# Attention sweep with runs of four heads instead of two, value parts added inside the sums

## The edit

A run takes all four heads: 8 runs, 256 steps with eight sides each. The high and low parts of a value go into the same PSUM columns by two matmuls with the same weights: 66 columns each for `sel`, 132 (four heads x 33) each for the mask. Masks are made for two tiles in one operation, five pairs ahead of the sweep, in a ring of seven pairs; `sel` and `side` are twice as large and have two and three places. Sides are shared out anew between VectorE and ScalarE. VectorE makes the mask last in a step. The diff, cut to its core (the loads of `left`, the sync engine's order and index names are left out):

```diff
--- before.py
+++ after.py
@@ -33,13 +33,12 @@
 WT = 8
 WB = WT * P
 ST = 2
-HP = 2
-PAIRS = H // HP
 ADJ_RING = 3
-MASKS_BEFORE = 33
-MASK_RING = MASKS_BEFORE + 35
+PAIRS_BEFORE = 5
+SEL_RING = 2
+SIDE_RING = 3
+MASK_RING = PAIRS_BEFORE + SEL_RING
...
     def load(self, sp, T):
-        u = T % ADJ_RING
+        u, w, t = T % ADJ_RING, T * ST // self.NT, T * ST % self.NT
         if T >= ADJ_RING:
             sp.wait_ge(self.mask_ready, T - ADJ_RING + 1)
-        sp.dma_start(self.adjr[:, u, :], self.adj_w[T // self.NT, :, T % self.NT, :]).then_inc(self.adj_in[u], 16)
+        sp.dma_start(self.adjr[:, u, :, :], self.adj_w[w, :, t:t + ST, :]).then_inc(self.adj_in[u], 16)
     def make(self, dve, T, mask, ident):
-        w, t, u = T // self.NT, T % self.NT, T % ADJ_RING
+        w, t, u = T * ST // self.NT, T * ST % self.NT, T % ADJ_RING
         dve.wait_ge(self.adj_in[u], 16 * (T // ADJ_RING + 1))
         if w * WT <= t < (w + 1) * WT:
-            diag = self.adjr[:, u, (t - w * WT) * P:(t - w * WT + 1) * P]
-            self.nc.vector.tensor_tensor(diag, diag, ident, ALU.add).then_inc(self.diag_done, 1)
-            self.diagonals += 1
+            for i in range(ST):
+                block = t + i - w * WT
+                diag = self.adjr[:, u, i, block * P:(block + 1) * P]
+                self.nc.vector.tensor_tensor(diag, diag, ident, ALU.add).then_inc(self.diag_done, 1)
+                self.diagonals += 1
             dve.wait_ge(self.diag_done, self.diagonals)
-        self.nc.vector.tensor_scalar(mask, self.adjr[:, u, :], 0.0, float(ONE),
+        self.nc.vector.tensor_scalar(mask[:, T % MASK_RING, :, :], self.adjr[:, u, :, :], 0.0, float(ONE),
                                      ALU.is_gt, ALU.mult).then_inc(self.mask_ready, 1)
...
+            def pairs_at_values(b):
+                first = 2
+                left = PAIRS_BEFORE - first
                 return range(first + b * left // NB, first + (b + 1) * left // NB)
             def parts(b, g, part):
-                return vals[:, b * TB:(b + 1) * TB, :, 1 - g, part, 0:D].rearrange("p t h d -> p h t d")
+                return vals[:, b * TB:(b + 1) * TB, :, part, 1 - g, 0:D].rearrange("p t h d -> p h t d")
...
-def sides_on_vector(k, last_window):
-    both = last_window or k in BOTH_STEPS
-    return tuple(hh * ST + ST - 1 for hh in range(HP)) if both else ((HP - 1) * ST + ST - 1,)
-BOTH_STEPS = (1, 3, 5, 7, 10, 12, 14, 17, 19, 21, 23, 26, 28, 30)
-SIDE_RING = 3
-SEL_RING = 3
-TAKE_AT = 2
-SUM_AT = (5, 6, 7, 8)
-ROWS_AT = (9, 13, 18)
-TANH_AT, SQUARE_AT = 11, 16
+TAKE_AT = 1
+SUM_AT = (3, 4, 5, 6, 7, 8)
+ROWS_AT = (10, 14, 19)
+TANH_AT, SQUARE_AT = 12, 17
+LEFT_AT = (2, 9, 15, 21)
+def sides_on_vector(w, k, last_window, no_mask):
+    if no_mask:
+        count = 4
+    elif w > 0 and k == TAKE_AT:
+        count = 5
+    elif w > 0 and (k in SUM_AT or k in ROWS_AT):
+        count = 2
+    else:
+        count = 3
+    return tuple(range(H * ST - count, H * ST))
 def attention_sweep(nc, N, masks, mask, vals, bias, left_t, att_d, square, right, scale01, ident):
@@ -515,25 +494,25 @@
     NT = N // P
     NW = N // WB
     STEPS = NT // ST
-    RUNS = NW * PAIRS
-    TOTAL = RUNS * STEPS
-    HC = 4 * DV
-    COLS = HP * HC + HP * 2 * DV
+    TOTAL = NW * STEPS
+    HC = 2 * DV
+    WHOLE = H * HC
+    COLS = WHOLE + H * DV
...
-        side = s.sb("side", [P, SIDE_RING, HP, ST, WB], I8)
-        sel = s.sb("sel", [P, SEL_RING, HP, ST, WB], U8)
...
-                def take_sums(run):
-                    if run > 0:
-                        act.wait_ge(summed, run)
-                    if run >= PAIRS and run % PAIRS == 0:
-                        act.wait_ge(reduced, run // PAIRS)
-                    for t in range(WT):
-                        act.wait_ge(block_done, run * WT + t + 1)
-                        nc.scalar.activation(sums[:, t, :], ps[:, t, 0:COLS], ACT.Copy).then_inc(taken, 1)
+                def take_block(w, t):
+                    act.wait_ge(block_done, w * WT + t + 1)
+                    nc.scalar.activation(sums[:, t, :], ps[:, t, 0:COLS], ACT.Copy).then_inc(taken, 1)
+                def may_take(w):
+                    if w > 0:
+                        act.wait_ge(reduced, w)
...
-                for run, w, pair, k, step in steps():
+                for w, k, step in steps():
                     if step >= SIDE_RING:
                         act.wait_ge(sel_ready, step - SIDE_RING + 1)
-                    if k == 0:
-                        act.wait_ge(left_in[run % 2], 16 * (run // 2 + 1))
-                    for j in range(HP * ST):
-                        if j not in sides_on_vector(k, w == NW - 1):
-                            hh, t = j // ST, k * ST + j % ST
-                            h = pair * HP + hh
-                            op = nc.scalar.activation(side[:, step % SIDE_RING, hh, j % ST, :], left[:, run % 2, hh, :],
-                                                      ACT.Sign, bias=right[:, t, h:h + 1])
-                    op.then_inc(side_act, 1)
-                    if run > 0 and k == TAKE_AT:
-                        take_sums(run - 1)
-                    if w > 0 and pair == 0 and k == TANH_AT:
+                    mine = [j for j in range(H * ST) if j not in own_sides(step)]
+                    takes = list(range(WT)) if w > 0 and k == TAKE_AT else []
+                    if takes:
+                        may_take(w - 1)
+                    for j in mine:
+                        h, i = j // ST, j % ST
+                        if k == 0 and i == 0:
+                            act.wait_ge(left_in[w % 2][h], 16 * (w // 2 + 1))
+                        op = nc.scalar.activation(side[:, step % SIDE_RING, h, i, :], left[:, w % 2, h, :],
+                                                  ACT.Sign, bias=right[:, k * ST + i, h:h + 1])
+                        if j == mine[-1]:
+                            op.then_inc(side_act, 1)
+                        for t in takes[:3]:
+                            take_block(w - 1, t)
+                        takes = takes[3:]
...
-                def put_together(run, stage):
-                    w, pair = run // PAIRS, run % PAIRS
-                    link = Chain(dve, chain_dve, run * OPS + (0, 1, 4, 6)[stage])
-                    heads = slice(pair * HP, (pair + 1) * HP)
-                    rows = [scale01[:, w * WT:(w + 1) * WT, g, heads].unsqueeze(3).to_broadcast([P, WT, HP, DV])
+                sides_made = 0
+                OPS = 5
+                def put_together(w, stage):
+                    link = Chain(dve, chain_dve, w * OPS + min(stage, OPS))
+                    rows = [scale01[:, w * WT:(w + 1) * WT, g, :].unsqueeze(3).to_broadcast([P, WT, H, DV])
                             for g in range(2)]
-                    below, above = by_head[:, :, :, 0, 0, :], whole[:, :, :, 0, :]
+                    below, above = chosen[:, :, :, 0, :], whole
                     if stage == 0:
-                        dve.wait_ge(taken, (run + 1) * WT)
-                        link(nc.vector.tensor_tensor(all_parts[:, :, :, 0, :], all_parts[:, :, :, 0, :],
-                                                     all_parts[:, :, :, 1, :], ALU.add))
+                        dve.wait_ge(taken, (w + 1) * WT)
+                        link(nc.vector.tensor_tensor(above, above, chosen[:, :, :, 1, :], ALU.subtract))
                     if stage == 1:
-                        link(nc.vector.tensor_tensor(above, above, by_head[:, :, :, 1, 0, :], ALU.subtract))
                         link(nc.vector.tensor_tensor(above, above, rows[0], ALU.mult))
+                    if stage == 2:
                         link(nc.vector.tensor_tensor(below, below, rows[1], ALU.mult))
-                    if stage == 2:
+                    if stage == 3:
                         link(nc.vector.tensor_tensor(above, above, below, ALU.add))
+                    if stage == 4:
                         link(nc.vector.reciprocal(rec[:, :, :], above[:, :, :, D]))
-                    if stage == 3:
-                        if pair == 0 and w > 0:
+                    if stage == 5:
+                        if w > 0:
                             dve.wait_ge(att_out, 16 * w)
-                        out = att[:, :, pair * HP * D:(pair + 1) * HP * D].rearrange("p t (h d) -> p t h d", h=HP)
+                        out = att[:, :, :].rearrange("p t (h d) -> p t h d", h=H)
                         nc.vector.tensor_tensor(out, above[:, :, :, 0:D],
-                                                rec[:, :, :].unsqueeze(3).to_broadcast([P, WT, HP, D]),
+                                                rec[:, :, :].unsqueeze(3).to_broadcast([P, WT, H, D]),
                                                 ALU.mult).then_inc(summed, 1)
...
-                def work_out_sides(run, k, step):
-                    nonlocal own_sides
-                    if k == 0:
```

(141 more changed lines are left out.)

57 lines of the change are left out of this document (21 added, 36 removed).

## The computation

```python
h = (x_tan @ W.T).reshape(n, H, D)                       # n = 8192, H = 4, D = 32
e_l = jnp.einsum('nhd,hd->nh', h, a_l)
e_r = jnp.einsum('nhd,hd->nh', h, a_r)
logits = leaky_relu(e_l[:, None, :] + e_r[None, :, :], negative_slope=0.2)
mask = (adj + jnp.eye(n) > 0)[:, :, None]
attn = jax.nn.softmax(jnp.where(mask, logits, -1e30), axis=1)
out = jnp.einsum('ijh,jhd->ihd', attn, h).reshape(n, -1)
```

## The kernel as it stood

| | us |
|---|---|
| time before, median of 3 runs | 2620.86 (2612.21 to 2643.47) |
| profiled execution, span of the slowest core | 2622.8 |
| spans of the 8 cores | 2576.9 to 2622.8 |
| PE busy | 2254.4 (86%), 28207 matmuls and as many weight loads |
| VectorE (DVE) busy | 2285.9 (87%) |
| ScalarE (ACT) busy | 1843.7 (70%) |
| 400 to 700 us, in the sweep | PE 274.89, DVE 286.93, ACT 270.14 of 300 |
| 40 to 160 us, ahead of the sweep | PE 56.87, DVE 94.57, ACT 42.53 of 120 |

### One profiled run, no edit

The page is one execution under the profiler, slowest core; times in us unless marked ns, Lnnn a source line. Parts: engine busy times, 40 slices in busy tenths (PEclk is TensorE's granted clock), DMA queues, the critical chain, the costliest instruction groups (busy, mean ns, idle before and its releaser), DMA issues. The chain is left out here.

```text
span 2622.8 us, 65713 instructions; the slowest of 8 cores (2576.9 to 2622.8 us)
## 1 busy us (share of the span) xinstructions
PE 2254.4 (86%) x28207; PEld 1957.4 (75%) x28207; DVE 2285.9 (87%) x3596; ACT 1843.7 (70%) x2614; POOL 320.9 (12%) x343
## 2 busy tenths in 40 slices
PE   3539899899999998898898898893789999969999
PEld 2439889889898898898898898893656666644565
DVE  5779999999999999999899899995789999975355
ACT  1359899898898898898898886683556666643111
POOL 0000000000000000000000000000357777730000
PEclk9869999999999999999999999997589999989988
DMA  5446555565565665665655655403100000039400
GB/s 163 154 133 186 178 185 177 186 186 170 187 193 162 188 192 162 186 186 165 183 182 172 182 176 164 128 2 108 38 1 1 1 1 1 1 100 316 162 5 5
DMA packets 114605, 345.44 MB, mean 132 GB/s; under 512 B 11253, under 2 KB 21493, under 8 KB 114058
## 3 DMA queue, kind: packets, MB, share of 16 engines
q1 hardware_dynamic: 109946, 336.18, 41.8%
q10 hardware_dynamic: 4368, 5.06, 0.7%
HBM read 336.35 MB, written 4.85 MB: 130 GB/s over the span
## 5 line engine op out<-in xcount | busy, mean ns | idle before, releaser
L632 ACT ACTIVATE att_side<-att_left,gat_right 128x1024 int8<-128x1024 f32 x1276 | 1352.4, 1139 | 192.1 <-DVE att_sel L721 179.5
L740 PE MATMUL att_ps_v<-gat_vals,att_sel 128*128 128x132 f16 x16384 | 1155.5, 223 | 203.5 <-DVE att_sel L721 195.6
L740 PEld LDWEIGHTS att_ps_v<-gat_vals,att_sel 128*128 128x128 fp8e4 x16384 | 1006.8, 98 | 240.6 <-DVE att_sel L721 226.8
L748 PE MATMUL att_ps_v<-gat_vals,gat_mask 128*128 128x132 f16 x8192 | 707.1, 221 | 0.0
L721 DVE TENSOR_TENSOR att_sel<-att_side,gat_mask 128x1024 uint32<-128x1024 uint32 x512 | 627.1, 1225 | 19.4 <-ACT att_side L632 2.9
L705 DVE TENSOR_SCALAR att_side<-att_left,att_neg_right 128x1024 uint8<-128x1024 f32 x772 | 554.8, 747 | 10.1 <-DMA att_left<-left_t 10.1
L748 PEld LDWEIGHTS att_ps_v<-gat_vals,gat_mask 128*128 128x128 fp8e4 x8192 | 543.1, 97 | 0.0
L130 DVE TENSOR_SCALAR gat_mask<-gat_adjr 128x1024 uint8<-128x1024 f32 x512 | 351.7, 687 | 52.8 <-DMA gat_adjr<-in_adj_w_dram 50.6
L873 POOL MEMSET ssm_ident<- 128x128 f32 x1 | 0.2, 204 | 1806.3 <-POOLq L573 1806.3
L1255 DVE SCALAR_TENSOR_TENSOR scan_cv<-scan_raw,ssm_cw,scan_cv 128x512 f32<-128x512 f32 x144 | 149.2, 1036 | 10.8 <-ACT scan_raw L1173 8.9
L1653 ACT ACTIVATE gnn_th<-gnn_ps_h 128x512 f32<-128x512 f32 (+1 forms) x48 | 28.6, 595 | 120.3 <-PE gnn_ps_h L1858 120.3
(11 more groups left out here) (287 smaller groups left out, 2417.0 us busy)
## 6 DMA issues: line engine op xcount, KB each, us to landing
gat_adjr<-in_adj_w_dram SPq DMA_DIRECT2D x512, 512.0 KB, 3.8
gnn_adjr<-in_adj_own_dram SPq DMA_DIRECT2D x16, 2048.0 KB, 17.5
att_left<-left_t SPq DMA_DIRECT2D x16, 1024.0 KB, 9.8
att_d<-att_att SPq DMA_DIRECT2D x8, 512.0 KB, 6.2
gnn_w<-in_w_t_dram SPq DMA_DIRECT2D x2, 1364.0 KB
gnn_w<-in_w_t_dram SPq DMA_DIRECT2D x2, 512.0 KB
out_dram<-gnn_xo SPq DMA_DIRECT2D x2, 256.0 KB, 2.3
gnn_w<-in_w_t_dram SPq DMA_DIRECT2D x1, 340.0 KB
```

Source lines behind the costliest of these rows:

```text
L632: op = nc.scalar.activation(side[:, step % SIDE_RING, hh, j % ST, :], left[:, run % 2, hh, :], ACT.Sign, bias=right[:, t, h:h + 1])
L740: nc.tensor.matmul(ps[:, b, hh * HC:(hh + 1) * HC], sel[:, step % SEL_RING, hh, i, b * P:(b + 1) * P].bitcast(F8), vals[:, k * ST + i, pai ...
L748: return nc.tensor.matmul(ps[:, b, HP * HC:COLS].rearrange("p (h x) -> p h x", h=HP), masks.place(mask, w * NT + t).squeeze(1)[:, b * P:(b ...
```

## A guess before measuring

The prediction took VectorE to set the sweep's pace, with TensorE and ScalarE just below: 2621 - 140 (VectorE's relief) + 30 (waits) = 2511, say 2515 us, range 2475 to 2780; faster by over 2% had 0.58.

## Measured

New time over old: 1.0153, so slower.

The kernel after takes 2669.98 us (median of 4 runs, 2662.73 to 2679.19), the kernel before beside it 2623.22 us: a ratio of 1.0153, 95% interval 1.010 to 1.0207. Ratios are those of runs in which neither half of the chip's cores was slowed by a lower granted clock. The profiled execution has a span of 2661.0 us (cores 2628.6 to 2661.0). The sweep begins at about 175 us in both kernels. From its first weight load to its last it went from a median of 1616 us over the eight cores (1604 to 1630) to 1662 us (1655 to 1676), and these 46 us are the loss: the work behind the sweep is the same and takes 801 to 808 us after and 802 to 831 us before, where the granted clock of that stretch was lower on the slowest cores (0.88 against 0.97 from 2300 us on, on the profiled ones).

A forecast was written before the change was run, and what follows sets the result against it.

The forecast's parts named there:

- VectorE's relief of about 140 us: VectorE in the sweep: longer ANDs, paired masks, fewer sides and no adding of parts save together about 140 us.
- longer ANDs: VectorE: half as many, twice as long ANDs save 256 fixed parts of about 0.15 us, 38 us.
- masks in pairs: VectorE: making masks two at a time saves about as much as the ANDs' 38 us.
- fewer sides: VectorE's sides fall from 772 to 724, at 0.72 us each, saving 35 us.
- no addition of the parts: VectorE: 16 operations of 1584 elements, 1.8 us each, go away, saving 29 us.
- 23 masks: Masks no longer made ahead of the sweep move into it, within the 351.7 us, at no extra cost.
- VectorE would set the new pace: Sweep step: VectorE 5.8 us, TensorE 5.7 and ScalarE about 5.6, both just below VectorE.
- The spacing of 66-column matmuls: TensorE in the sweep: 66 columns take 0.030 us, scaled from 0.0575 us for 132, giving a 5.7 us step.
- the load of 97 ns: TensorE: a weight load, 98 ns for 128 fp8 columns, is mostly latency and should hide behind 66 columns.
- The rival that was named: TensorE: load and matmul pair floor above 30 ns; at 40 ns, 6.96 us a step, about 2780 us; slower by over 2%: 0.30.
- some 30 us: Sweep: time given back in waits, with three engines this close and only two places of `sel`.

## Afterwards

### Why the prediction named the wrong side

The main cause of the measured outcome: TensorE, which the change makes the pacing engine, stalls for its own instructions. The attention sweep has 40960 pairs of weight load and matmul instead of 24576; their program comes by DMA in blocks of 16 KB (128 pairs), beside the adjacency at some 175 GB/s, and at 130 to 156 of about 320 block ends on a core the next block came late. That costs 133 to 154 us on a core. With the adjacency transfers cut to an eighth and every instruction kept, the stalls vanish and the kernel takes 2502.93 us, 0.9488 of the kernel before beside it, where the changed kernel took 2669.98 us, 1.0153 of the kernel before beside it. With the traffic kept and one matmul of 132 columns in the place of two of 66 they vanish too, and it takes 2458.74 us, a ratio of 0.9309.

The forecast was 2515 us, faster by about 4%, with VectorE as the pacing engine; it came out slower by 1.5%. Point by point:

- VectorE's relief of about 140 us (longer ANDs, masks in pairs, fewer sides, no addition of the parts): over the whole kernel the first three measured 41 + 39 + 53 us, and the addition of 28.8 us is gone. The sum is right for the sweep, in part by luck. The sides shrank by 53 us of busy time where 35 were forecast. The masks gave only 23 us inside the sweep (329.2 to 306.6), where about 38 were forecast: 23 masks, 16 us, that were made ahead of it moved in, and the sweep still begins at about 175 us, so they were not free, as the forecast had them. 41 + 23 + 53 + 29 are 146 us.
- That VectorE would set the new pace was wrong, though by little: with the adjacency transfers cut to an eighth TensorE needs 5.9 us a step, and with one wide matmul in the place of two, where VectorE and ScalarE set the pace, a step takes 5.7.
- The spacing of 66-column matmuls, forecast at 0.030 us: measured 0.0314. Right in size, and the load of 97 ns does hide behind the matmuls; but 128 x 0.0014 us in each of 256 steps is 46 us, just enough to put TensorE behind VectorE. The Trainium skill, in TensorE: Matmul & The Clock Gate, section Back-to-back issue gap, gives N / 2.4 + 2.5 ns for the isolated gap at full clock, which makes, as an estimate, 30.0 and 57.5 ns; this trace agrees for 132 columns and shows 31.4 for 66. For a stream of pairs of load and matmul the same section states about 81 ns at 128 columns; here the pairs are 57.5 ns apart at 132 columns, and the measurement decides.
- The rival that was named, a floor above 0.030 us for each pair of load and matmul, priced at 0.040 us and 2780 us, is not what made the kernel slow: between stalls the 0.0314 us hold for whole blocks of 128 pairs. That 2669.98 us lie between the forecast and this rival's time is no merit of the rival.
- The step that failed is the one that priced all waits at "some 30 us". It counted TensorE's instructions by the time that each streams and not by the bytes of program that they need. In the place of 30 us stand the stalls: the sweep with them is 1662 us long, without them (adjacency transfers cut to an eighth) 1513, a difference of 149. Without them the kernel was measured at 0.949 of the time before; the forecast of 2515 is 0.960 of 2621.

Against the kernel before, the sweep's sum is then 1616 - 103 (VectorE's load lifted, up to TensorE's own limit, as the run with an eighth of the adjacency shows) + 149 (stalls) = 1662 us. Both terms are differences of measured sweeps; the stalls added up one by one, 133 to 154 us, agree with the second. Doubling the matmuls is not what costs by itself: with the two 66-column matmuls put alone into the kernel before, its time stayed (2636.43 us, ratio 1.0001, 0.9957 to 1.0045), as most of the 66.0 us of such stalls fell into TensorE's waits for VectorE. It took the relief of VectorE to bring them onto the path. The larger adjacency transfers of the change add to it: with transfers of 512 KB and packets of 4 KB, as before, in the place of 1024 KB and 8 KB the changed kernel took 2640.64 us, 1.0004 of the time before (0.996 to 1.0047), and the stalls were 100 to 128 us.

The Trainium skill bears on this in Runtime: NRT & Kernel Launch, section Instruction fetch mechanics: the sequencer refills its instruction memory in blocks of 16 KiB (256 instructions) over a DMA queue of its own while it executes, at a cost that is "mostly hidden". The block size agrees with the 128 pairs between stalls. The cost is hidden in the kernel before, but for 8.5 us of issue, and in the changed kernel with an eighth of the adjacency, where 8 stalls or fewer are left on a core; it is not where pairs are 0.031 us apart beside full adjacency traffic.

### What to carry to other kernels

Before splitting matmuls, count instructions as bytes: pairs of load and matmul, times 128 bytes, over the time of the stretch, and ask which data traffic runs at the same time and how much of it is queued when a block is wanted. The sign is stalls in the middle of a group, put down to "issue" and whole blocks of 128 pairs apart, beside more packets on the instruction queue. Look for it before taking work off the engine that sets the pace, as the slack of the next engine may be what hides it.

### What the runs showed of the hardware

- TensorE went on 1.44 us (median, 1.2 to 1.65) after the packet of its next instruction block had landed, in 147 of 148 stalls on the profiled core of the changed kernel; the packet itself takes 0.92 us there (median; 1.34 us at the 95th percentile, 1.75 at most).
- That packet starts a median of 2.35 us after the first pair of a block beside 174 GB/s of traffic, and 0.33 us beside 40 GB/s. Its own duration is the same, 0.92 and 1.00 us.
- Blocks are 5.2 us apart on average in the changed kernel and 4.7 us with an eighth of the adjacency. With one matmul of 132 columns for two of 66 they are 7.6 us apart, and no wait of TensorE in the sweep is put down to issue beside some 200 GB/s of traffic.
- A pair of fp8 weight load (128 columns) and matmul of 66 columns goes through in 0.0314 us for a whole block, with weights that are the same in two successive pairs loaded each time (44591 loads, 44591 matmuls on the page). No second load was dropped.
